# Queries through one product matrix, keys as the normed rows, and an unrolled tokenizer in a vision tower on one core

**Profiler page.** How to read it: one execution, slowest core, us unless ns; L and a number is a source line. 1 busy time by engine, 2 the same in 40 slices (tenths; PEclk the granted TensorE clock), 3 DMA queues, 4 the chain that set the end, 5 groups by cost and what they waited for, 6 DMA issues and landing times. The chain is left out here.

```text
span 2593.3 us, 50015 instructions
## 1 busy us (share of the span) xinstructions
PE 2291.9 (88%) x18646; PEld 1817.4 (70%) x18646; DVE 1711.4 (66%) x3311; ACT 1433.1 (55%) x2440; POOL 1073.8 (41%) x1011
## 2 busy tenths in 40 slices
PE   3879999999999984889999999999982988888896
PEld 1446888888888873446888888888871655555564
DVE  3893666666766673893666766766663777777775
ACT  2345566666666662345566666666661655555653
POOL 0243344444444461243344444445462244444442
PEclk9999999999999997999999999999995999989998
DMA  2000000100101012000000100110023133333310
GB/s 87 25 32 9 10 18 18 34 17 18 34 21 30 18 35 89 25 32 9 10 18 18 34 18 18 34 33 19 18 66 98 27 96 90 92 89 100 90 43 21
DMA packets 87768, 103.17 MB, mean 40 GB/s; under 512 B 30733, under 2 KB 65814, under 8 KB 87532
## 3 DMA queue, kind: packets, MB, share of 16 engines
q1 hardware_dynamic: 71980, 69.66, 9.0%
q0 software_dynamic: 13376, 30.34, 4.3%
q10 hardware_dynamic: 2176, 0.01, 0.0%
HBM read 59.14 MB, written 45.21 MB: 40 GB/s over the span
## 5 line engine op out<-in xcount | busy, mean ns | idle before, releaser
L681 PE MATMUL ps<-arena 128*128 128x256 f16 (+4 forms) x3136 | 895.6, 286 | 67.8 <-DVE arena L1611 35.5
L682 PE MATMUL ps<-arena 128*128 128x256 f16 (+4 forms) x3136 | 895.0, 285 | 0.0
L683 PE MATMUL ps<-arena 128*128 128x256 f16 (+4 forms) x3136 | 894.6, 285 | 0.0
L989 POOL TENSOR_TENSOR arena<-arena 128x512 f16<-128x512 f32 x512 | 561.0, 1098 | 699.5 <-ACT arena L1031 691.2
L1020 ACT ACTIVATE arena<-ps 128x512 f32<-128x512 f32 x512 | 306.0, 598 | 525.2 <-PE ps L683 524.8
L1182 PE MATMUL ps<-arena 128*128 128x257 f16 x2048 | 561.1, 274 | 28.3 <-DVEq L721 28.3
L1079 DVE TENSOR_TENSOR arena<-ps,arena 128x512 f32<-128x512 f32 x480 | 331.1, 690 | 360.2 <-ACT arena L1020 357.1
L1184 PE MATMUL ps<-arena 128*128 128x257 f16 x2048 | 558.1, 273 | 0.0
L1183 PE MATMUL ps<-arena 128*128 128x256 f16 x2048 | 557.7, 272 | 0.0
L681 PEld LDWEIGHTS ps<-arena 128*128 128x128 f16 (+1 forms) x3136 | 308.2, 98 | 172.0 <-issue 55.6
L1025 ACT ACTIVATE arena<-arena,score 128x512 f32<-128x512 f32 x512 | 365.4, 714 | 0.0
(11 more groups left out here) (237 smaller groups left out, 2571.3 us busy)
## 6 DMA issues: line engine op xcount, KB each, us to landing
token_rows<-arena SPq DMA_DIRECT2D x16, 1026.0 KB
arena<-in_L_ffn_w SPq DMA_DIRECT2D x16, 1024.0 KB, 7.7
arena<-in_xT SPq DMA_DIRECT2D x16, 512.0 KB, 4.2
residual_rows<-arena SPq DMA_DIRECT2D x16, 512.0 KB, 2.9
arena<-residual_rows SPq DMA_DIRECT2D x16, 512.0 KB, 4.4
out_tokens<-arena SPq DMA_DIRECT2D x16, 512.0 KB
arena<-token_rows,arena POOLq DMA_INDIRECT x88, 4.0
out_tokens<-arena POOLq DMA_INDIRECT x88, 2.7
```

Of the source, the lines that this page charges most:

```text
L681: nc.tensor.matmul(out, x_hi, y_hi, start=start and i == 0, stop=False)
L682: nc.tensor.matmul(out, x_hi, y_lo, start=False, stop=False)
L683: last = nc.tensor.matmul(out, x_lo, y_hi, start=False, stop=stop and i == len(parts) - 1)
L989: pool.tensor_tensor(g.pl[:, v % RING], kept(v), g.ph[:, v % RING], ALU.subtract).then_inc(s.p_lo2, 1)
```

**Old kernel.**

| what | value |
|---|---|
| time, median of 3 runs | 2600.44 us |
| the profiled execution, its time / its span | 2595.3 us / 2593.3 us |
| TensorE busy (matmul) | 2291.9 us, 88% |
| VectorE busy | 1711.4 us, 66% |
| ScalarE busy | 1433.1 us, 55% |
| GpSimd busy | 1073.8 us, 41% |
| mean granted clock of TensorE | 0.957 |
| stretch 0 to 46 us (setup, class row, start): TensorE / VectorE busy | 8.70 / 10.96 us |
| stretch 46 to 215 us (first tokenizer): TensorE / VectorE busy | 139.33 / 138.59 us |
| stretch 246 to 1120 us (first attention, then the next image's start): TensorE / VectorE busy | 810.60 / 574.28 us |
| convolution of two successive strips begins on VectorE | 134.11 us, 154.85 us |

**Reference program.**

```python
# tokenizer
xn = x * scale + shift                          # batch norm, per channel
y  = depthwise_conv_3x3(xn) + conv_b
h  = einsum('bnc,dc->bnd', y, lin_w) + lin_b
h  = concatenate([cls_tok, h], axis=1)          # 4097 rows of 256
# attention, on a = layernorm(h)
Q, K, V = a @ Wq + bq, a @ Wk + bk, a @ Wv + bv
h  = h + softmax(Q @ K.T / 16) @ V
# experts: one per token, with a capacity, two layers with a relu between
h  = h + ffn(layernorm(h))
```

**Patch.** The change has six parts.

- Setup makes the product of the key and query weights (from transposed inputs) on TensorE, with the two bias vectors that go with it. Queries are made with this product, and the split normed rows are the keys; the four products, evacuations and subtractions of a strip that made queries and keys become two. The key's bias that remains per query row goes into the attention as an added row term (`q_row`, `c_row`), with eight more small matmuls in the product for the class key of each block, and four more small VectorE instructions.
- The tokenizer is written out strip by strip instead of as a loop.
- The norm of the rows moves from VectorE to ScalarE.
- The values are rounded to their high part by ScalarE straight from PSUM, and VectorE makes the low part from PSUM; before, both came from a float32 copy, and GpSimd made the low part.
- A fourth tap of the convolution goes to TensorE; VectorE keeps five.
- The bias of the linear layer is added in two instructions of 512 elements instead of four of 256. The class row and the buffers follow.

```diff
-UPPER = 3
+UPPER = 4
+UP, TURN, PROJ = 2, 4, 6
...
+        @block.tensor
+        def _(pe):
+            pe.wait_ge(s.qkv_in, 16 * 3)
+            for i in range(DC):
+                cols = slice(i * P, (i + 1) * P)
+                for e in range(DC):
+                    nc.tensor.matmul(ps[:, i, 0:D], g.w_raw[:, 0, e, cols], g.w_raw[:, 1, e], start=e == 0,
+                                     stop=e == DC - 1)
...
+            def norm(i):
+
+                act.wait_ge(s.rstd, i + 1)
+                wait(act, s.aT, i)
+                for t in range(SUB):
+                    nc.scalar.activation(g.a[:, t], g.h[:, t], ACT.Identity, scale=g.rstd[:, t:t + 1],
+                                         bias=g.away[:, t:t + 1])
+                act.drain().then_inc(s.a, 1)
+
+            def high(i):
 
                 act.wait_ge(s.aT, i + 1)
-                wait(act, s.proj, i * 6 - 5)
-                nc.scalar.activation(g.a_hi[:, k], ps[:, 2:4], ACT.Copy, scale=A_SCALE).then_inc(s.a_hi, 1)
+                nc.scalar.activation(g.k_hi[:, :, cols(i)], ps[:, TURN:TURN + DC], ACT.Copy, scale=A_SCALE)\
+                    .then_inc(s.a_hi, 1)
...
-            def project(i):
-                for m in range(6):
-
-                    act.wait_ge(s.proj, i * 6 + m + 2)
-                    act.wait_ge(s.p_lo, i * 6 + m + 1)
-                    bias = g.bqk[:, m // 2, m % 2:m % 2 + 1] if m < 4 else 0.0
-                    nc.scalar.activation(g.p_f[:, m % 2], ps[:, 4 + m % 2], ACT.Identity,
-                                         scale=g.ratio[:, m // 2:m // 2 + 1], bias=bias)
-                    act.drain().then_inc(s.p_f, 1)
-                    out, src = projected(m, i, (g.q_hi, g.k_hi, g.v_hi))
-                    nc.scalar.activation(out, src, ACT.Copy).then_inc(s.p_hi, 1)
-
+            def queries(i, c):
+
+                act.wait_ge(s.proj, i * 4 + c + 1)
+                wait(act, s.q_lo, (i - 1) * DC + c + 1)
+                nc.scalar.activation(g.p_f[:, c], ps[:, PROJ + c], ACT.Identity, scale=g.ratio[:, 0:1],
+                                     bias=g.bq[:, c:c + 1])
+                act.drain().then_inc(s.q_f, 1)
+                nc.scalar.activation(g.q_hi[:, c, cols(i)], g.p_f[:, c], ACT.Copy).then_inc(s.q_hi, 1)
+
+            def values(i, half):
+
+                t = i * SUB + 2 * half
+                act.wait_ge(s.proj, i * 4 + DC + half + 1)
+                nc.scalar.activation(g.v_hi[:, t:t + 2, 0:D], ps[:, PROJ + half].rearrange("p (t d) -> p t d", d=D),
+                                     ACT.Copy, scale=g.ratio[:, 1:2]).then_inc(s.v_hi, 1)
+
+            for i in range(2):
+                padded(i)
+            start(0)
+            for i in range(2, 4):
+                padded(i)
+            start(1)
+            for i in range(4, NQB):
+                padded(i)
+            for i in range(1, NQB + 2):
+                if i + 1 < NQB:
+                    start(i + 1)
+                if i >= 2:
+                    for c in range(DC):
+                        queries(i - 2, c)
+                if i <= NQB:
+                    norm(i - 1)
+                if i >= 2:
+                    for half in range(2):
+                        values(i - 2, half)
+                if i <= NQB:
+                    high(i - 1)
...
-            def low(i):
-                for m in range(6):
-                    pool.wait_ge(s.p_hi, i * 6 + m + 1)
-                    out, src = projected(m, i, (g.q_lo, g.k_lo, g.v_lo))
-                    hi, _ = projected(m, i, (g.q_hi, g.k_hi, g.v_hi))
-                    pool.tensor_tensor(out, src, hi, ALU.subtract).then_inc(s.p_lo, 1)
-
...
+            def low(i, c):
+                pool.wait_ge(s.q_hi, i * DC + c + 1)
+                pool.tensor_tensor(g.q_lo[:, c, cols(i)], g.p_f[:, c], g.q_hi[:, c, cols(i)], ALU.subtract)\
+                    .then_inc(s.q_lo, 1)
...
         def _(pe):
             def upper(i):
 
-                pe.wait_ge(s.xn, i + 1)
+                pe.wait_ge(s.xn, min(i + 2, NQB))
...
-            def project(i, k):
+            def project_queries(i, c):
                 pe.wait_ge(s.a_lo, i + 1)
-                for m in range(6):
-                    pe.wait_ge(s.p_f, i * 6 + m + 1)
-                    w, c, out = m // 2, m % 2, ps[:, 4 + m % 2]
-                    for t in range(1 if w < 2 else 2):
-                        n = 0
-                        for q in range(DC):
-                            for x, y in ((g.w_hi, g.a_hi), (g.w_hi, g.a_lo), (g.w_lo, g.a_hi)):
-                                if w < 2:
-                                    last = nc.tensor.matmul(out, x[:, w, q, c * P:(c + 1) * P], y[:, k, q],
-                                                            start=n == 0, stop=n == 5)
-                                else:
-                                    last = nc.tensor.matmul(out[:, t * D:(t + 1) * D],
-                                                            y[:, k, q, (2 * c + t) * P:(2 * c + t + 1) * P], x[:, w, q],
-                                                            start=n == 0, stop=n == 5)
-                                n += 1
-                    last.then_inc(s.proj, 1)
-
-            def one(i, k, stages):
-                if "a" in stages:
+                wait(pe, s.v_lo, (i - 1) * 2 + c + 1)
+                products(nc, ps[:, PROJ + c], [(g.w_hi[:, 0, q, c * P:(c + 1) * P], g.w_lo[:, 0, q, c * P:(c + 1) * P],
+                                                g.k_hi[:, q, cols(i)], g.k_lo[:, q, cols(i)]) for q in range(DC)])\
+                    .then_inc(s.proj, 1)
+
+            def project_values(i, half):
+                pe.wait_ge(s.q_f, i * DC + half + 1)
+                for u in range(2):
+                    t = i * SUB + 2 * half + u
+                    keys = slice(t * P, (t + 1) * P)
+                    mm = products(nc, ps[:, PROJ + half, u * D:(u + 1) * D],
+                                  [(g.k_hi[:, q, keys], g.k_lo[:, q, keys], g.w_hi[:, 1, q], g.w_lo[:, 1, q])
+                                   for q in range(DC)])
+                mm.then_inc(s.proj, 1)
+
+            upper(0)
+            for i in range(NQB + 2):
+                if i + 1 < NQB:
...
+                    if tap == UPPER + 1 and i >= 3:
+                        values_low(i - 3, 0)
+                        values_low(i - 3, 1)
+                    if tap == UPPER + 2 and i >= 2:
+                        low(i - 2)
...
-                for t in range(SUB):
-                    nc.vector.tensor_tensor(g.h[:, t], ps[:, t // 2, (t % 2) * D:(t % 2 + 1) * D], g.lin_b[:], ALU.add)
+                wait(dve, s.a, i)
+                for u in range(2):
+                    nc.vector.tensor_tensor(g.h[:, 2 * u:2 * u + 2], ps[:, u].rearrange("p (t d) -> p t d", d=D),
+                                            g.lin_b[:].unsqueeze(1).to_broadcast((P, 2, D)), ALU.add)
                 dve.drain().then_inc(s.h_made, 1)
                 stats(nc, dve, g, g.h, SUB)
+                nc.vector.tensor_scalar(g.away[:], g.mv[:, :, 0], -1.0, None, ALU.mult)
                 dve.drain().then_inc(s.var, 1)
 
-            def norm(i):
-                dve.wait_ge(s.rstd, i + 1)
-                wait(dve, s.aT, i)
-                for t in range(SUB):
-                    nc.vector.tensor_scalar(g.a[:, t], g.h[:, t], g.mv[:, t, 0:1], g.rstd[:, t:t + 1],
-                                            ALU.subtract, ALU.mult)
-                dve.drain().then_inc(s.a, 1)
-
-            def low(i, k):
+            def low(i):
                 dve.wait_ge(s.a_hi, i + 1)
-                nc.vector.scalar_tensor_tensor(out=g.a_lo[:, k], in0=ps[:, 2:4], scalar=A_SCALE, in1=g.a_hi[:, k],
-                                               op0=ALU.mult, op1=ALU.subtract)
+                nc.vector.scalar_tensor_tensor(out=g.k_lo[:, :, cols(i)], in0=ps[:, TURN:TURN + DC], scalar=A_SCALE,
+                                               in1=g.k_hi[:, :, cols(i)], op0=ALU.mult, op1=ALU.subtract)
                 dve.drain().then_inc(s.a_lo, 1)
 
-            def one(i, k, stages):
-                if "b" in stages:
-                    conv(i, k)
-                if "c" in stages:
+            def values_low(i, half):
+                t = i * SUB + 2 * half
+                dve.wait_ge(s.v_hi, i * 2 + half + 1)
+                nc.vector.scalar_tensor_tensor(out=g.v_lo[:, t:t + 2], in0=ps[:, PROJ + half].rearrange(
+                    "p (t d) -> p t d", d=D), scalar=g.ratio[:, 1:2], in1=g.v_hi[:, t:t + 2, 0:D],
+                    op0=ALU.mult, op1=ALU.subtract).then_inc(s.v_lo, 1)
+
+            for i in range(NQB):
+                conv(i)
+                if i >= 1:
                     rows(i - 1)
-                if "d" in stages:
-                    low(i - 2, k)
-                if "c" in stages:
-                    norm(i - 1)
-
-            rounds(dve, one)
+            rows(NQB - 1)
```

(151 more changed lines are left out.)

173 lines of the change are left out of this document (86 added, 87 removed).

**Estimate beforehand.** VectorE was taken to pace the tokenizer before, TensorE and VectorE together after, at 17.8 us a strip. 46 + 3 - 11 - 3 - 6, about 29 us gained, gave 2570 us, range 2545 to 2592.

**After the run.** About level: a run takes 0.42% more time than it did.

The changed kernel takes 2613.98 us (2607.43 to 2619.41, 11 runs); beside it the kernel before took 2603.93 us (11 runs). The ratio is 1.0042, with a 95% interval of 1.0031 to 1.0052: about 11 us slower, where 29 us less were forecast. The profiled executions differ by more (2593.3 and 2612.1 us of span). That of before was quick in its last part: from the shift of the second attention's last block to the end it took 688.2 us, and 694.5 to 702.8 us in the five other profiles of this study, though the code of the experts is the same. This is probably chance, as the profiled execution of before was 8.6 us quicker than the median of its runs; there is only one profile of before, so it is not shown. What follows compares stretches ahead of that part.

The account below looks back on a forecast made before the run.

Parts of the forecast that it names:

- What sets the pace before: Tokenizer before the change: VectorE sets the pace of a 20.7 us strip and hardly idles; TensorE, with gaps, follows.
- The work of each engine after the change: Tokenizer strip after the change: some 16.5 us for VectorE, 17.2 us for TensorE, near 9 us for ScalarE.
- The two engines pace each other: Tokenizer after the change: the limit passes to TensorE at 17.2 us, VectorE close at 16.5; 17.8 us a strip taken.
- room: Tokenizer strip: ScalarE, near 9 us of work, was said to have spare time.
- 2.9 us less, times 16 strips, 46 us: Tokenizer: each of 16 strips gets 2.9 us shorter, at 17.8 instead of 20.7 us, 46 us in all.
- The shorter tail may give 2 to 4 us more: End of each image's tokenizer: a shorter tail may give 2 to 4 us more gain.
- Setup and first taps, 6 us: Loss ahead of the strips: setup's added products, reductions and a wait, 4 us; first taps awaiting a second strip, 2 us.
- The attention, 11 + 3 us: Loss in 32 attention blocks: eight more small matmuls at 0.34 us each block, 11 us; longer VectorE chain, perhaps 3 us.
- The way to the other side: Attention chain stalls TensorE over 1.5 us in each of 32 blocks, tokenizer gains only 1.5 us a strip; slower 0.06.

**Why the prediction was wrong.**

2570 us were forecast, with a range of 2545 to 2592; 2613.98 us were measured, outside it and on the other side of before. The main cause: the tokenizer was to bring 43 us (46 by its strips and 3 by its ends, less 6 for setup and first taps) and brought nothing, because the low parts of the values, put in the middle of VectorE's convolution, closed a ring of waits through all the engines. With the low parts of the values and keys moved to the end of the convolution, and nothing else, the kernel took 2588.98 us, 0.9938 of before: about 27 us less than the changed one. The rest of the 43 us went at the starts and ends of the images. What turned a gain of nothing into a loss is the added row term in the attention: it costs about 10 us (with it left out the kernel took 2606.16 us, 1.0002 of before, with it 1.0042), of 14 that were forecast.

- **What sets the pace before: right.** VectorE did (18.68 us busy of a strip's 20.74, and no wait for another engine), partly through taps slowed from 1.42 to 2.83 us a pair while GpSimd subtracted. After the change no steady pair took over 1.45 us. The Trainium skill, in "GPSIMD Engine Reference", section "Key points", says that GpSimd shares its SBUF interfaces with VectorE and contends with VectorE instructions that have two SBUF inputs, as a tap has; the trace agrees, with those 2.83 us.
- **The work of each engine after the change: near for TensorE, too much for VectorE.** 17.2 us a strip were forecast for TensorE, and it was busy for 16.87. VectorE was put at 16.5 us and was busy for 12.94: the forecast took its terms off the strip's 20.7 us, of which 2.1 were idle, and put the slowed taps at 3 us where they were 4.2. The mistake was thus not that too much work was left.
- **"The two engines pace each other", 17.8 us a strip: the step that failed.** It sums work by engine and takes the larger sum, and it gave ScalarE "room" (8.12 us busy in the trace) without asking when ScalarE does its part. The strip took 19.54 us with no engine full: VectorE stood still for 5.50 us in each convolution, until ScalarE had evacuated the queries, normed the rows and rounded the values. The kernel and its diff show all of this ahead of a run: the place of the low parts in the tap loop, the norm ahead of the values in ScalarE's order, and the linear layer's wait for the bias, which VectorE adds only after the convolution. Followed round once with durations of before (bias 1.4, linear layer 3.7, two query products 2.7, queries' evacuation 1.4, norm 1.4, values 1.4, then low parts, three pairs of taps and the keys' part, 1.4 + 4.3 + 1.2) it gives an estimated 19 us. With the low parts at the end of the convolution a strip took 17.70 us: nearly the forecast's number, which was the pace of the better order and not of this one. No run changed ScalarE's order or gave the norm back to VectorE, so what those parts of the ring cost by themselves stays open.
- **"2.9 us less, times 16 strips, 46 us": wrong in its rate.** From the begin of the first to the end of the last convolution the two images gained 5.5 and 7.8 us. With the low parts at the end they gained 24.9 and 22.9 us, 48 together, which is near 46, but by luck and not by sixteen equal gains. In the second image the first three strips went from 41.7 to 35.8 us, the next four, at full pace, from 83.2 to 70.8, and the last convolution from 13.4 to 8.9. In the changed kernel the same three took 36.9, 78.1 and 15.5 us: the last convolution, which holds the stall, had become longer.
- **"The shorter tail may give 2 to 4 us more": wrong in sign.** From the last convolution to the attention the images took 38.6 and 38.7 us before, and 42.5 and 42.2 after, 7 us more. The stages of the last strips run one after the other there, and the rows of the last strip now wait for the norm of the strip before, which ScalarE does only after the queries (one wait of 10.7 us in the trace). This was read, and no run undid it alone.
- **Setup and first taps, 6 us: near.** The setup took only 0.7 us more, but the first convolution of each image began 3.9 and 3.7 us later against the stretch ahead of it, by the wait for a second strip and by 16 instead of 12 matmuls, part of them at the half clock. With the low parts at the end, the starts and ends together were 20 us longer than before, and so 28 of the 48 us were left.
- **The attention, 11 + 3 us: a little high in sum, and off in the terms.** The run without the row term gave about 10 us back. The eight matmuls cost 0.2 us a block, not 0.34, since they overlap with the eight ahead of them. The longer chain of small VectorE instructions cost nothing in most blocks, and in the last one of each image it made TensorE's wait ahead of the shift about 3 us longer (1.24 us before, 4.27 after).
- **The way to the other side** that was named, 2640 us by a stall of TensorE of over 1.5 us in each of the 32 blocks of the attention, was not the one that came: a block became 0.2 us longer. Its second condition, a tokenizer that gains only 1.5 us a strip, did come, with 1.2 us, and for a reason that was not named.

**What to carry to other kernels.**

Sums of work per engine give a bound, not a pace. Where engines run their programs in order and work on several stages at once, follow one turn through the waits that the new order makes, from a buffer's release back to the same release, with durations from the trace; the longest such ring is the pace if it is over the largest sum. An instruction that waits for another engine belongs at the end of a long run of its own engine's work, not in its middle, unless what it waits for is surely done by then. And price the start and the end of each run of strips by themselves: here, with the ring open, they took back 20 of the 48 us that the strips had gained.

**What the runs showed that was not expected.**

- Taking work from TensorE made the kernel slower. With one tap of four given back to VectorE, which had the idle time for it, TensorE's wait per strip grew from 1.60 to 3.31 us, the granted clock fell to half for a stretch in each steady strip (0.68 over the linear layer, 1.00 with four taps), and the linear layer took 5.38 instead of 3.69 us. The whole went from 1.0042 to 1.0083. The wait's length alone does not tell when this happens: in the same trace a linear layer behind a wait of 2.50 us took 3.69 us at a granted clock of 1.00, and one behind 1.94 us took 5.38 us at 0.68.
- Very small VectorE instructions are not small while GpSimd works. In the chain of the attention one of 128 x 2 took 0.98 us while GpSimd subtracted float32 buffers, where the two ahead of it, with GpSimd idle, took 0.16 and 0.23; and a pair of 128 x 128 took 1.73 us, where before the change it fell for the most part into GpSimd's idle time and took 0.48. So a part of what the longer chain cost in the last block is that it moved these instructions beside GpSimd's work.
